# A DLRM tower with pairwise interactions: three one-hot lookups extended to a second tile, and earlier loads and moves

**Profile.** How to read it: one execution, slowest core, us unless ns; L and a number is a source line. 1 busy time by engine, 2 the same in 40 slices (tenths; PEclk the granted TensorE clock), 3 DMA queues, 4 the chain that set the end, 5 groups by cost and what they waited for, 6 DMA issues and landing times.

```text
span 256.2 us, 6245 instructions
## 1 busy us (share of the span) xinstructions
PE 236.5 (92%) x2491; PEld 220.1 (86%) x2491; DVE 151.0 (59%) x424; ACT 131.4 (51%) x264; POOL 164.3 (64%) x171
## 2 busy tenths in 40 slices
PE   0999995988959999699999999999999999999995
PEld 0466384987759999699999999999999999999994
DVE  7599999998984933570592467059245705921001
ACT  0577716668043625644763585476358547634121
POOL 6777787887777777777777777777777775000000
PEclk9999999999979999999999999999999999999999
DMA  5941202403556120302132121213112121210200
GB/s 139 320 150 37 56 17 50 90 10 96 151 144 205 25 47 15 73 14 59 18 72 49 22 67 25 59 20 68 49 19 64 21 55 19 55 35 10 57 4 1
DMA packets 14896, 15.92 MB, mean 62 GB/s; under 512 B 4956, under 2 KB 12736, under 8 KB 14873
## 3 DMA queue, kind: packets, MB, share of 16 engines
q1 hardware_dynamic: 9625, 12.91, 18.7%
q0 software_dynamic: 5248, 2.70, 6.0%
HBM read 9.91 MB, written 0.00 MB: 39 GB/s over the span
## 4 chain that ended last, share of the span: by engine, by line
PE 54%; POOL 30%; issue 9%; DMA 4%; DVE 1%; ACT 0%; SPq 0%; POOLq 0%
POOL rows L418 30%; PE banks L780 26%; PE banks L788 16%; PE banks L827 3%; PE banks L817 2%; DMA sums<-sums 2%; PE banks L818 2%; PE banks L809 1%; DMA rows<-in_tbl,idx 1%; DVE pairs L526 1%; PE banks L938 1%; DMA idx<-in_ids 1%; PE banks L833 1%; PE banks L807 1%; PE banks L930 0%
## 5 line engine op out<-in xcount | busy, mean ns | idle before, releaser
L418 POOL DMA_INDIRECT rows<-in_tbl,idx x164 | 162.7, 992 | 50.7 <-issue 49.7
L780 PE MATMUL banks<-blocks,pairs 128*123 128x108 f32 (+1 forms) x1024 | 93.2, 250 | 5.2 <-ACT blocks L970 3.1
L780 PEld LDWEIGHTS banks<-blocks,pairs 128*123 128x123 f32 (+1 forms) x1024 | 91.4, 167 | 6.3 <-ACT blocks L970 3.5
L990 ACT ACTIVATE sums<-banks 123x432 f32<-123x432 f32 (+2 forms) x104 | 55.5, 538 | 43.6 <-PE banks L780 40.6
L788 PE MATMUL banks<-sums,wr_mem 115*128 115x128 f32 (+3 forms) x496 | 60.5, 281 | 4.2 <-DMA sums<-sums 3.2
L788 PEld LDWEIGHTS banks<-sums,wr_mem 115*128 115x128 f32 (+3 forms) x496 | 58.3, 196 | 5.1 <-DMA sums<-sums 3.3
L970 ACT ACTIVATE blocks<-feats 32x640 f32<-32x640 f32 (+1 forms) x64 | 36.3, 568 | 12.7 <-DVE banks L509 12.1
L612 DVE TENSOR_TENSOR h_sb<-banks,h_dense 128x512 f32<-128x512 f32 x7 | 4.8, 691 | 52.7 <-PE banks L818 52.7
L526 DVE TENSOR_TENSOR pairs<-banks,feats 128x512 f32<-128x512 f32 (+3 forms) x32 | 33.7, 1054 | 0.0
L520 DVE TENSOR_TENSOR pairs<-banks,feats 128x128 f32<-128x128 f32 (+8 forms) x116 | 30.5, 329 | 0.1
L507 DVE STREAM_TRANSPOSE feats<-rows 128x192 f32<-128x192 f32 (+2 forms) x27 | 14.6, 542 | 21.9 <-DMA rows<-in_tbl,idx 21.9
(11 more groups left out here) (68 smaller groups left out, 185.3 us busy)
## 6 DMA issues: line engine op xcount, KB each, us to landing
rows<-in_tbl,idx POOLq DMA_INDIRECT x164, 2.3
sums<-sums SPq DMA_DIRECT2D x8, 216.0 KB
hot_idx<-in_hot_ids SPq DMA_DIRECT2D x4, 384.0 KB, 5.5
hot_idx<-in_hot_ids SPq DMA_DIRECT2D x4, 320.0 KB, 5.2
hot_tables<-in_tbl SPq DMA_DIRECT2D x8, 125.0 KB
sums<-sums SPq DMA_DIRECT2D x8, 120.0 KB
wr_mem<-in_w_t SPq DMA_DIRECT2D x1, 896.0 KB, 9.6
wr_mem<-in_w_t SPq DMA_DIRECT2D x1, 768.0 KB, 6.1
```

Source lines behind the costliest of these rows:

```text
L418: pool.indirect_dma_start(rows[t % 2][:, f * K:(f + 1) * K], None, tables[f], bass.IndirectOffsetOnAxis(ap=idx[t % 2][:, f:f + 1], axis=0) ...
L780: last = pe.matmul(banks[0:ROWS[c], RING[k % 3], (r - r0) * width:(r - r0 + 1) * width], pairs[c][:, r, :], blocks[:, r, :, COL0[c]:COL0[c ...
L990: act.activation(sums[0:ROWS[c], UNIT0[c]:UNIT0[c] + COLS[c], r0 * Q:(r0 + n) * Q].rearrange("w c (r q) -> w c r q", q=Q), banks[0:ROWS[c] ...
```

**Timings so far.**

- time, median of 3 runs: 258.27 us
- time of the profiled execution: 258.01 us
- its span in the trace: 256.2 us
- mean granted TensorE clock: 0.993
- TensorE matmul busy: 236.5 us (92%), 2491 instructions
- VectorE busy: 151.0 us (59%)
- ScalarE busy: 131.4 us (51%)
- GpSimd busy: 164.3 us (64%), of it 164 gathers 162.7 us
- chain that ended last, by engine: TensorE 54%, GpSimd 30%, issue 9%, DMA 4%

**Reference program.**

```python
e = stack([tbl_f[ids[:, f]] for f in range(26)], axis=1)          # (1024, 26, 32)
x1 = einsum('bik,bjk,hij->bhk', e, e, W1) + b1[None, :, None]     # 128 h
x2 = einsum('bik,bjk,hij->bhk', x1, e, W2) + b2[None, :, None]
z = concatenate([x1, x2], axis=1).sum(-1)                         # (1024, 256)
h = concatenate([z, dense_ctx], axis=1)                           # dense_ctx: (1024, 16)
h = maximum(h @ W_top1 + b_top1, 0)                               # 512
h = maximum(h @ W_top2 + b_top2, 0)                               # 256
y = h @ W_top3
```

**Change tried.** Fields 0, 1 and 2 are looked up by one-hot from tile 1 on instead of from tile 2, so tile 1 has 23 gathers; VectorE copies the three fields' rows for tile 1 straight out of PSUM. Their one-hots get 896 columns instead of 768. The memories that hold the one-hots are cut anew; the ids of fields 0 and 1 are kept in the memory of the top weights (`wt1_z`, `wt2_sb`), and those of the others in two slots. The fields are multiplied in four groups instead of five: fields 3 and 4 between the first and the second part of tile 0's last product, fields 5, 6 and 7 inside tile 1. The first ids are loaded sooner, the top weights are loaded sooner, and the moves of tile 0's sums come ahead of the packing of the weights. On VectorE some comparisons change places.

```diff
-HOT_FROM = (2, 2, 2, 2, 3, 3, 3, 3)
+HOT_FROM = (1, 1, 1, 2, 3, 3, 3, 3)
-HOT_GROUPS = ((0, 1), (2,), (3,), (4, 5), (6, 7))
-HOT_BANKS = (6, 7, 6, 7, 7)
+HOT_GROUPS = ((0, 1), (2,), (3, 4), (5, 6, 7))
+HOT_BANKS = (6, 7, 6, 7)
...
-        hot_parts = (own_parts, sum_parts, weight_parts, own_parts, u_parts, own_parts, u_parts, own_parts)
+        hot_parts = (
+            ((own_flat, 0, 6), (sums_flat, 0, 2)),
+            ((sums_flat, 2 * HOT_W[0], 5), (wr_mem, 0, 3)),
+            ((wr_mem, 3 * HOT_W[1], 4), (own_flat, 0, 4)),
+            ((own_flat, 0, 4), (own_flat, 4 * HOT_W[3], 4)),
+            ((u_flat, 0, 4), (u_flat, 4 * HOT_W[4], 4)),
+            ((own_flat, 0, 4), (own_flat, 4 * HOT_W[5], 4)),
+            ((u_flat, 0, 4), (u_flat, 4 * HOT_W[6], 4)),
+            ((own_flat, 0, 4), (own_flat, 4 * HOT_W[7], 4)))
...
+        slots = (wt1_z[:, :, :].rearrange("h l n -> h (l n)").bitcast(I32),
+                 wt2_sb[:, :, :].rearrange("h m n -> h (m n)").bitcast(I32),
+                 slot_a, slot_a, slot_b, slot_a, slot_b, slot_a)
+        slot_after = (None, None, None, 2, None, 3, 4, 5)
...
             sp.dma_start(w1_sb.rearrange("i a b -> i (a b)"), w1).then_inc(w1_loaded, 16)
+            sp.dma_start(row_sb[:, :], table_row).then_inc(row_loaded, 16)
+            load_hot_ids(0)
             sp.wait_ge(dense_zeroed, 2)
...
             load_w2(0, slice(B0, FIELDS))
-            sp.dma_start(row_sb[:, :], table_row).then_inc(row_loaded, 16)
-            load_hot_ids(0)
...
             load_hot_tables(2)
-            load_hot_ids(4)
+            sp.wait_ge(hot_ready, 2 * HOT_PARTS)
+            sp.dma_start(wt1_z[:, :, :], wt1[0:2 * H, :].rearrange("(l h) n -> h l n", l=2)).then_inc(top_loaded, 16)
+            sp.dma_start(wt2_sb[:, :, :], wt2.rearrange("(m h) n -> h m n", h=P)).then_inc(top_loaded, 16)
             load_hot_tables(3)
+            move_sums(0, 0, before=False)
             sp.wait_ge(turn_kept, PACKED_TURNS)
             pack(wr, weights_moved)
             host(wr, weights_moved, *HOST)
             load_hot_ids(5)
-            move_sums(0, 0, before=False)
             load_hot_ids(6)
-            load_hot_tables(4)
-            sp.dma_start(wt1_z[:, :, :], wt1[0:2 * H, :].rearrange("(l h) n -> h l n", l=2)).then_inc(top_loaded, 16)
-            sp.dma_start(wt2_sb[:, :, :], wt2.rearrange("(m h) n -> h m n", h=P)).then_inc(top_loaded, 16)
+            load_ids(0, 1)
             load_hot_ids(7)
-            load_ids(0, 1)
...
-            for t in range(HOT0):
-                gather(0, t)
+            gather(0, 0, first=range(0, SS))
+            gather(0, 1, first=range(HOT_FIRST, SS))
...
             def turn_s(t):
                 if t:
                     feats_free(0, t)
-                transpose(0, t, 0)
+                    dve.wait_ge(hot_made, HOT_PARTS * HOT_FIRST)
+                    for n in (0, 1):
+                        fs = slice(HOT_GROUPS[n][0], HOT_GROUPS[n][-1] + 1)
+                        hot = hot_bank(n)[:, :, 0:R]
+                        dve.tensor_copy(feats[:, :, fs].rearrange("p r f -> p f r"), hot)
+                        dve.tensor_copy(feats_ps[:, fs, :], hot)
+                    transpose(0, t, 0, first=HOT_FIRST)
+                else:
+                    transpose(0, t, 0)
...
             early_s(0)
-            make_one_hot(1, (1,))
...
             within_b(1)
-            make_one_hot(2)
+            make_one_hot(1, (1,))
+            make_one_hot(2, (0,))
...
             early_l(0)
+            make_one_hot(2, (1,))
...
             early_l(1)
+            early_r(1)
             make_one_hot(5)
-            early_r(1)
             make_one_hot(6)
             make_one_hot(7)
...
             z1(0, 0, z_ps[:, 0, :]).then_inc(z_made, 1)
-            hot(3)
             pe.wait_ge(top_loaded, 16 * 2)
             tile(0, 1, first=True)
...
+            act.wait_ge(feats_made[0], 2)
             keep_hot(0)
             keep_hot(1)
             keep_hot(2)
             first_columns(0, 1)
             keep_z(0, 0)
             last_columns(0, 1)
-            keep_hot(3)
             tile(0, 1, first=True)
```

More of the change, by code:

```diff
@@ L26 @@
 HOT = range(0, M0)
-HOT_FROM = (2, 2, 2, 2, 3, 3, 3, 3)
-HOT0 = min(HOT_FROM)
-HOT_EARLY = HOT_FROM.count(HOT0)
+HOT_FROM = (1, 1, 1, 2, 3, 3, 3, 3)
+HOT0 = 2
+HOT_FIRST, HOT_EARLY = (sum(t0 <= t for t0 in HOT_FROM) for t in (1, 2))
 HOT_N = (TILES - HOT0) * R
 HOT_CHUNKS = 8
-HOT_GROUPS = ((0, 1), (2,), (3,), (4, 5), (6, 7))
-HOT_BANKS = (6, 7, 6, 7, 7)
+HOT_GROUPS = ((0, 1), (2,), (3, 4), (5, 6, 7))
+HOT_BANKS = (6, 7, 6, 7)
 HOT_PARTS = 2
-PART_CHUNKS = HOT_CHUNKS // HOT_PARTS
 assert sorted(ORDER) == list(range(FIELDS)) and [i for g in HOT_GROUPS for i in g] == list(HOT)
@@ L189, in dlrm_tower @@
         wr = wr_mem[:, :].rearrange("w (u h) -> w u h", h=H)
[L193 to L197, removed]
         u_flat = u_mem[:, :, :].rearrange("p j u -> p (j u)")
-        own_flat = sb("one_hot", [P, HOT_PARTS * PART_W])[:, :]
-        own_parts, u_parts, weight_parts = parts_in(own_flat), parts_in(u_flat), parts_in(wr_mem)
-        sum_parts = parts_in(sums[:, :, :].rearrange("w u n -> w (u n)"))
@@ L203, in dlrm_tower @@
-        hot_parts = (own_parts, sum_parts, weight_parts, own_parts, u_parts, own_parts, u_parts, own_parts)
-        def one_hot(i, h, c, q=range(Q)):
-            at = c * (Q * hot_n(i))
-            return hot_parts[i][h][0:tables[i].shape[0] // HOT_CHUNKS, at + q.start * hot_n(i):at + q.stop * hot_n(i)]
-        HOT_FEATS0 = HOT_PARTS * PART_W
+        OWN = HOT_CHUNKS * Q * HOT_N
+        own_flat = sb("one_hot", [P, OWN])[:, :]
+        sums_flat = sums[:, :, :].rearrange("w u n -> w (u n)")
@@ new lines, in dlrm_tower @@
+        HOT_W = [Q * hot_n(i) for i in HOT]
+        hot_parts = (
[7 more added lines that the diff above has]
+            ((own_flat, 0, 4), (own_flat, 4 * HOT_W[7], 4)))
@@ new lines, in chunks_of, with parts_before @@
+        def chunks_of(i, h):
+            first = sum(n for _, _, n in hot_parts[i][:h])
+            return range(first, first + hot_parts[i][h][2])
+        def one_hot(i, h, c, q=range(Q)):
+            mem, at, _ = hot_parts[i][h]
+            at += (c - chunks_of(i, h).start) * HOT_W[i]
+            return mem[0:tables[i].shape[0] // HOT_CHUNKS, at + q.start * hot_n(i):at + q.stop * hot_n(i)]
+        def parts_before(i, h):
+            mem, at, n = hot_parts[i][h]
+            ends = [HOT_PARTS * j + k + 1 for j in range(i + 1) for k in range(HOT_PARTS)
+                    if (j, k) < (i, h) and hot_parts[j][k][0] is mem
+                    and hot_parts[j][k][1] < at + n * HOT_W[i]
+                    and at < hot_parts[j][k][1] + hot_parts[j][k][2] * HOT_W[j]]
+            return max(ends, default=0)
@@ L210, in dlrm_tower @@
+        HOT_FEATS0 = HOT_CHUNKS * HOT_W[4]
         hot_feats = u_flat[:, HOT_FEATS0:HOT_FEATS0 + len(HOT) * HOT_N].rearrange("p (i n) -> p i n", i=len(HOT))
@@ L213, in dlrm_tower @@
         y_sb = own_flat[:, TOP2 // P * BATCH:TOP2 // P * BATCH + Y_SETS * P]
-        HOT_SLOTS = 2
-        hot_idx = sb("hot_idx", [P, HOT_SLOTS, HOT_W], I32)
+        hot_idx = sb("hot_idx", [P, HOT_W[2] + HOT_W[4]], I32)
+        slot_a, slot_b = hot_idx[:, 0:HOT_W[2]], hot_idx[:, HOT_W[2]:HOT_W[2] + HOT_W[4]]
+        slots = (wt1_z[:, :, :].rearrange("h l n -> h (l n)").bitcast(I32),
+                 wt2_sb[:, :, :].rearrange("h m n -> h (m n)").bitcast(I32),
+                 slot_a, slot_a, slot_b, slot_a, slot_b, slot_a)
+        slot_after = (None, None, None, 2, None, 3, 4, 5)
         banks = ctx.enter_context(nc.psum_tensor("banks", [P, 8, BANK], F32))
@@ L241, in hot_ps, with hot_bank @@
         def hot_ps(n, i):
-            at = HOT_GROUPS[n].index(i) * hot_n(i)
+            at = sum(hot_n(j) for j in HOT_GROUPS[n] if j < i)
             return banks[:, HOT_BANKS[n], at:at + hot_n(i)]
+        def hot_bank(n):
+            fields = HOT_GROUPS[n]
+            return banks[:, HOT_BANKS[n], 0:len(fields) * hot_n(fields[0])].rearrange("p (i n) -> p i n", i=len(fields))
         Z1_BANK, H1_BANKS, H2_BANKS = 0, (2, 3, 4, 6), (7, 1)
@@ L307, in load_hot_ids @@
             def load_hot_ids(i):
[L308 to L312, removed]
+                if slot_after[i] is not None:
+                    sp.wait_ge(hot_ready, (slot_after[i] + 1) * HOT_PARTS)
+                sp.dma_start(slots[i][:, 0:HOT_W[i]],
+                             hot_ids[:, HOT_AT[i]:HOT_AT[i] + HOT_W[i]].broadcast_to([P, HOT_W[i]])).then_inc(
+                    hot_ids_loaded[i], 16)
             def load_hot_tables(n):
@@ L338, in _ @@
             load_hot_ids(2)
+            load_hot_ids(4)
             load_hot_ids(3)
@@ L414, in gather @@
                 pool.sem_inc(gather_started, 1)
-                for n, fields in enumerate(GROUPS):
+                for n, fields in enumerate((first, *GROUPS[1:])):
```

(34 more changed lines are left out.)

**Outcome.** Run time went down by 1.1%.

The changed kernel takes 256.09 us (median of ten runs) against 258.28 us; the ratio is 0.989, 95% interval 0.986 to 0.993. It is faster, by less than 2%. Ratios leave out the runs that took over 1.5% longer than the fastest of their kernel, so they are not the quotient of the two medians. The profiled execution took 254.39 us against 258.01, a gain of 3.62 us in the trace.

The account below looks back on a forecast made before the run. GpSimd's row gathers were taken to set the pace until tile 2, TensorE from there on. Tile 1 from 79.1 us plus 26.4 starts tile 2 near 105.5, 3.4 us sooner, giving 254.8 us, range 253.0 to 257.6.

Parts of the forecast that it names:

- Fewer gathers, tile 2's rows 3.75 us sooner: GpSimd's gather chain: three gathers fewer in tile 1 bring everything gathered after them 3 x 1.25 = 3.75 us sooner.
- Pairs were forecast at 105.1 us: Before tile 2's matmuls: its pairs are ready at about 108.9 - 3.75 = 105.1 us.
- TensorE free for tile 1 near 77.5 us: End of tile 0: second one-hot field fills the 2.81 us wait, moves precede packing; z done near 77.5 us.
- Tile 1 held by its gathers, beginning near 79.1 us: Start of tile 1: its matmuls, begun at 82.86 us after its last rows, could start 3.75 us sooner, near 79.1.
- Tile 1 lasting 26.4 us: TensorE in tile 1: 24.0 us now plus one field of 2.38 us, ending at about 79.1 + 26.4 = 105.5 us.
- Tile 0's matmuls 1.2 us later, hidden: Before tile 0's sums: wider comparisons, partly repaid by earlier ids, delay 1.2 us, hidden behind the gathers.
- The wider comparisons were to cost VectorE 2.4 us more: VectorE before tile 0's sums: three fields' comparisons widen by a sixth, 4.84 us for eight becoming about 5.6.
- One-hot 7 in the memory of one-hot 5, the way to 260 us: Tile 1: TensorE stands for field 7's comparisons (about 3.8 us) and early delay shows: about 260 us; slower overall 0.05.
- the 3.4 forecast: Start of tile 2: near 105.5 us instead of 108.89, 3.4 us sooner, the remaining tiles keeping their length.

**Why the forecast of 254.8 us was right, and which of its steps failed.**

**The main cause.** Tile 1 issues 23 gathers instead of 26, and the last rows of tile 2, at the end of GpSimd's chain of one gather every 1.25 us, are used 3.6 us sooner; tile 2's matmuls began at 105.31 instead of 108.89 us and everything behind kept its length. With the three gathers put back into the changed kernel its time was 1.002 (0.998 to 1.006) of the kernel before's, against 0.989 with them gone; in a trace at full clock putting them back cost 2.3 of the 3.6 us, and the rest of the loss was in no trace. But the gathers alone do not carry it: left out of the kernel before, tile 2's pairs were ready at 103.90 us and TensorE came at 106.94, an execution of 255.96 us. The other part is TensorE's own work, which the change also brought forward by 3.7 us at tile 1.

**Fewer gathers, tile 2's rows 3.75 us sooner: right.** Pairs were forecast at 105.1 us and were ready at 105.16. Some luck is in the match: the last gather of tile 2 was issued 4.6 us sooner (97.81 instead of 102.39 us), and its rows then took 3.7 us from issue to use instead of 2.7.

**TensorE free for tile 1 near 77.5 us: right, at 76.88.** A second one-hot field, 2.36 us of matmuls, fills the wait for moves, and no one-hot stands between z and tile 1 any more. The forecast does not name the part that the clock has in it. Before, the last 34 matmuls of this kind ahead of z took 1.35 + 4.57 = 5.92 us, in two pieces:

```profile
69.04 1.35 PE L788 MATMUL banks<-sums,wr_mem 126*128 126x128 f32 x10 [0.42 <-DMA sums<-sums]
...
73.21 4.57 PE L788 MATMUL banks<-sums,wr_mem 128*128 128x128 f32 x24 [2.81 <-DMA sums<-sums]
```

With the wait filled they ran at a granted clock of 1.00 and took 4.06 us. At the old rate z would have come near 78.7 us, and tile 1 as much later (an estimate from these rows).

**Tile 1 held by its gathers, beginning near 79.1 us: right by the number, wrong by the cause.** The match is luck. Tile 1 began at 79.12 us, but its rows were transposed at 72.93 without a wait, and with the three gathers put back it still began at 79.67 us. ScalarE held it: it read z of tile 0 before it laid out the last block columns. With these two swapped, tile 1 began at 76.89 us. The mistake was to read the row at 80.22 us in the trace before as the pace of the gathers. Its own gather had been issued at 73.96 us, and TensorE did not wait for it, as two one-hot fields kept it busy until tile 1 began at 82.86:

```profile
72.46 0.41 SPq L388 DMA_DIRECT2D wt_z<-in_wt  x1
72.90 0.47 SPq L389 DMA_DIRECT2D wt_sb<-in_wt  x1
...
73.96 1.10 POOL L418 DMA_INDIRECT rows<-in_tbl,idx  x1 [0.31 <-issue]
...
80.57 2.36 PE L850 MATMUL banks<-one_hot,hot_tables 125*32 125x160 f32 x64
```

Those rows took 6.3 us from issue to use, against 2.7 us for the last of tile 2, while two loads of 512 KB each, started just ahead, and smaller loads kept the DMA engines busy for 0.72 of their time in 73.2 to 77.7 us. The change issues the two loads at 44.61 us; in the changed kernel with all 26 gathers, where they run as early, the last rows of tile 1 took 3.2 us from issue (72.25) to use (75.41), with the DMA engines busy for 0.12 of 72 to 76 us. So the traffic, and not the pace of the gathers, fits the late row; the two loads were not moved alone. The gather's own record is 1.10 us long (73.96 to 75.06), and VectorE still waited for its rows until 80.22, so in this trace the end of that record was not the arrival of the rows.

**Tile 1 lasting 26.4 us: right**, 105.31 - 79.12 = 26.19 us. **Tile 0's matmuls 1.2 us later, hidden: right by the size, 1.45 us, wrong in how it comes about.** The wider comparisons were to cost VectorE 2.4 us more before tile 0's sums; all 24 of them took 15.37 us against 14.65, 0.7 more. Longer waits came on top: VectorE stood 3.90 us in this stretch (1.45 for ids, 1.02 for rows, 1.43 for ScalarE) against 2.99 for ids before. Nor did the gathers hide it, since TensorE worked from tile 0 to z with waits of no more than 0.8 us and tile 1 followed z. The delay cost next to nothing because tile 2's pairs (105.16) were as late as TensorE (105.23).

**One-hot 7 in the memory of one-hot 5, the way to 260 us: did not happen.** VectorE did wait 6.49 us for that memory, and TensorE did not wait for VectorE. The timeline after:

```profile
90.27 3.84 DVE L519 TENSOR_SCALAR one_hot<-hot_idx,row_sb 125x640 f32<-125x640 int32 x8 [6.49 <-PE banks L885]
90.90 2.17 PEld L885 LDWEIGHTS banks<-u_mem,hot_tables 125*32 125x32 f32 x64
91.03 2.36 PE L885 MATMUL banks<-u_mem,hot_tables 125*32 125x160 f32 x64
93.07 2.17 PEld L885 LDWEIGHTS banks<-one_hot,hot_tables 125*32 125x32 f32 x64
93.20 2.36 PE L885 MATMUL banks<-one_hot,hot_tables 125*32 125x160 f32 x64
```

Field 6, in another memory, stands between fields 5 and 7 and gives the comparisons time.

**Left out of the sum: TensorE's clock.** The trace gained 3.62 us, close to the 3.4 forecast; the median gained 2.2, because six of ten runs at a mean clock of 0.992 or 0.993 took about 1.8 us more than the four at 1.000. Without anything in TensorE's 2.24 us before tile 1, eight of sixteen runs of the changed kernel were at 0.992 or 0.993; with matmuls in it, or with 0.69 us of it left by ScalarE's order, all nineteen runs were at 0.999 or above. That ties the lower clock to that wait; a fall behind it is not shown in a trace, as every traced run of the changed kernel was at 1.000. The trace before shows what such a fall is, in three stretches around the wait for moves (the columns are the stretch in us, its length, each engine's busy time with its instructions, granted clock, DMA share, GB/s):

```profile
68.00:70.40 2.40, 1.97 (x26) 1.40 (x18) 1.99 (x6) 0.33 (x1) 1.79 (x3) 1.00 0.55 163
70.40:73.20 2.80, 0.00 (x0) 0.00 (x0) 2.77 (x11) 2.22 (x3) 2.19 (x3) 1.00 0.43 100
73.20:77.70 4.50, 4.49 (x25) 4.50 (x26) 2.69 (x6) 0.81 (x2) 3.44 (x4) 0.62 0.72 193
```

After 2.8 us without a matmul the mean granted clock was 0.62 (0.50 in 73.20 to 76.60 us and 0.99 in 76.60 to 77.70), and 24 matmuls took 4.57 us; 24 of the same shape took 2.89 us in tile 2 (from 113.24 us), at clock 1.00. Not every wait in this trace had a fall behind it: after 3.10 us without a matmul before 43.65 us and 2.07 us before 108.89 us the clock was 1.00. Before the change that fall cost next to nothing, since tile 1's blocks were ready only at 82.67 us and TensorE stood 2.07 us before tile 2; after it, tile 1 begins as soon as TensorE and ScalarE let it, and TensorE stands no more than 0.1 us at tile 2, so that a fall behind the wait would be paid in full.

**What to carry to other kernels.**

Where two chains meet, sum both to the meeting point and take the later; one change to one of them is worth only the distance to the other. A late arrival is not yet a slow issuer: look when the transfer was issued, and what else was in the DMA engines. And once a wait of TensorE lies on its own chain, allow for runs at a lower clock, as here, with 2.24 us of it, eight of sixteen were at 0.992 or 0.993, and look for the order of another engine that takes the wait away.

**What was not expected of the hardware.**

With a wait of 2.24 us ahead of tile 1, the mean clock was 0.992 or 0.993 in eight of sixteen runs of one program and 0.999 or 1.000 in the others; filling it with 1.95 us of useless matmuls left none of six runs at a lower clock and gave a ratio of 0.984 (0.979 to 0.989) against 0.989 (0.984 to 0.994), intervals that still overlap. The float32 fillers of 128 columns cost twice what I had counted: sixteen stand as 32 matmuls in the trace and took 3.74 us, not 1.8, and eight stand as 16 and took 1.95 us. The gathers do not keep their pace either: in three executions of programs that are alike until then, the 44th began at 61.90, 62.62 and 63.22 us.
